# Joining the self-attention, the third norm, the routing and the feed-forward network of a transformer block into one program

## The chip, the cores and the metric

The kernel runs on one core of one Trainium2 chip. The metric is the device time of one execution in microseconds (us). A core has five engines that matter here: TensorE (PE; its weight loads are PEld), VectorE (DVE), ScalarE (ACT), GpSimd (POOL) and SyncE (SP, which issues transfers). Each runs its own list of instructions in order, and they wait for each other through semaphores.

## The reference

2048 tokens of 512 features go through three residual layers, each behind a norm without scale and bias:

```python
x = x + cross_attention(layernorm(x), ctx)          # 64 sequences of 32 queries, 257 keys, 16 heads
x = x + differential_attention(layernorm(x))        # 8 heads of 2 x 128; softmax(A1) - lam * softmax(A2)
x = x + ffn(layernorm(x))
def ffn(xf):
    one_hot = top-1 of softmax(xf @ gate_w.T)                       # 2 experts
    masked = xf[None] * one_hot.T[:, :, None]                       # rows of the other expert are zero
    h = relu(masked @ w1[e] + b1[e])                                # e = 0, 1; hidden 2048
    routing = sum_e (h @ w2[e] + b2[e])
    return routing + relu(xf @ sw1 + sb1) @ sw2 + sb2
```

A row that an expert does not get still adds relu(b1) @ w2 + b2 of that expert. That is the same row for all tokens, and the kernel calls it the idle row of the expert.

## The kernel before, in words

Every large product is made of three passes (`three_pass`, L105): an operand is split into a high part and the rest (names ending in `_hi` and `_lo`), and hi·hi, hi·lo and lo·hi are accumulated. A product of 512 tokens by 512 features is 48 matmuls of 128x512. ScalarE makes the high part, VectorE or GpSimd the rest.

The work is a chain of programs (`nc.Block`), and each program has one instruction list per engine, written out by hand. The first norm and the queries are `block_a`. `block_bc` (L366) loops over 32 pairs of sequences of the cross-attention and then over the 32 stages of the self-attention: 8 heads, 4 groups of 512 tokens each (`c_stage`, once per engine). In stage n the engines project group n, score it, and finish earlier groups: `c_attend(n-1)`, and `c_output(n-2)`, the product with the head's part of Wo, which VectorE scales and adds to `x_res` (`c_add`, L1197). The head's weights are loaded and split in the same stages.

Then the semaphores are cleared, all engines meet, and `block_d` (L1504) runs four programs one after the other. (1) The third norm, class `Norm` under the name n3, with the square root on ScalarE, 64 transposes (`n_turned`), the splits `x_t_hi` and `x_t_lo`, and the gate's products; GpSimd adds the summed b2 rows to `x_res` (L1582). (2) `shared_ffn` under the name s0 runs chunk 0 of the shared expert over 4 groups (`s_hid_ps`, `s_out_ps`; 512 of the 2048 hidden features are a chunk). Beside it run the routing on VectorE, 16 scatters of rows to the experts' slots (L1715, with a reload of the rows per group, L1700), and the 32 idle sums (`idle_sum`, L1752), each of which adds one tile of w2 scaled by relu(b1). (3) The routed program: the slots are 5 groups (the last one half as wide) by 4 chunks (`r_turned`, `r_hid_ps`, `r_out_ps`); chunks are gathered by expert through indirect transfers, and the results go to `out_slots`. (4) `shared_ffn` under the name s1 runs the other three shared chunks, fetches the routed rows (L2038) and adds them.

In all of them a `Hidden` stage computes four tiles m: product, relu on VectorE (L1355), high part on ScalarE (L1360), rest on GpSimd (L1364); the product of group n runs ahead of the output of group n-1, so that TensorE has work while the other engines finish the hidden tiles. At a program's first product and after its last one there is no such cover.

Of the kernel before, what the change touches and what calls it, by code (L numbers as in the profile page):

```python
# [29 lines left out]
P = 128  # L30
D = 512
# [28 lines left out]
SHARED0 = 2 * CHUNKS_PER_EXPERT  # L60
SLOT_CONST_COLS = [(0, TILES), (TILES, TILES + GROUPS), (TILES + GROUPS, TILES + GROUPS + CHUNKS_PER_EXPERT)]
# [51 lines left out]
class Norm:  # L113
# [72 lines left out]
    def vector_lo(self, dve, g, hi, lo):  # L186
        for s in range(GT):
            dve.wait_ge(self.hi_ready, g * GT + s + 1)
            dve.tensor_tensor(lo(s), self.turned[s % 2][:, :, :], f32(hi(s)), ALU.subtract).then_inc(self.lo_ready, 1)

# [175 lines left out]
def block_bc(nc, at, pb, sem, io, x, ident, cos_k, sin_k, key_last, value_last, weights, ctx_raw, ctx_loaded):  # L366
# [12 lines left out]
    own_head = at("own_head", [P, RG])  # L379
    keys_last = at("keys_last", [P, KT * 2, RG])  # L380
    main_max = at("main_max", [P, 2, RG])
    row_max = at("row_max", [P, 2, RG])
    neg_max = at("neg_max", [P, 2, RG])
    row_sum = at("row_sum", [P, 2, RG])
    last_above = at("last_above", [P, 2, RG])
    last_exp = at("last_exp", [P, 2, RG])
    row_total = at("row_total", [P, 2, RG])
    row_inv = at("row_inv", [P, RG, 2])
    p_last = at("p_last", [P, RG, 2])
# [3 lines left out]
    heads_main = at("heads_main", [P, RG, 2, TQ])  # L393
    heads_t = at("heads_t", [P, RG, P])
    heads_hi, heads_lo = at("heads_hi", [P, RG, P], F32R), at("heads_lo", [P, RG, P], F32R)

# [37 lines left out]
    ln_var_all = at("ln_var_all", [P, TILES])  # L434
    ln_var = at("ln_var", [P, TILES])
    ln_mean = at("ln_mean", [P, TILES])
    ln_rstd = at("ln_rstd", [P, TILES])
    EARLY, LATE = slice(0, TILES - GT), slice(TILES - GT, TILES)
    LN_STEPS = 3
# [10 lines left out]
    c_heads = attention[:, :, 0:2 * DH]  # L450
    c_scores = attention[:, :, 2 * DH:2 * DH + 2 * TQ].rearrange("p j (i k) -> p i j k", k=TQ)
# [63 lines left out]
    c_x_added = sem("c_x_added")  # L515
    STEPS = 5
# [41 lines left out]
    with nc.Block() as block:  # L558
        @block.sync
        def _(sp):  # L560
# [35 lines left out]
            c_load(sp, "o", w_o_raw, 0)  # L596
            for h in range(HEADS - 1):
# [6 lines left out]
                c_load(sp, "o", w_o_raw, h + 1)  # L604

        @block.gpsimd
        def _(gp):
# [33 lines left out]

            def c_rms(n):
# [3 lines left out]
            def c_stage(n, h, g, next_head):  # L646
                if next_head:
                    c_split_lo(gp, "qk", w_qk_raw, w_qk, h + 1)
                if n >= 1:
                    c_rms(n - 1)  # L650
                if next_head:
                    c_split_lo(gp, "v", w_v_raw, w_v, h + 1)

# [4 lines left out]
            c_stages(c_stage)  # L658
            c_rms(LAST)

        @block.scalar
        def _(act):
# [85 lines left out]

            def c_stage(n, h, g, next_head):
# [5 lines left out]
                if n in (1, 2):  # L755
                    ln_hi(n + 1, range(GT))
                c_proj_out(n, 2)
# [3 lines left out]
                if next_head:  # L761
                    c_split_hi(act, "qk", w_qk_raw, w_qk, h + 1)
                c_proj_out(n, 4)
# [39 lines left out]
            for f in range(2):  # L803
                c_out_hi(LAST - 1, f)
            c_heads_out(LAST)
            for f in range(2):
                c_out_hi(LAST, f)
            c_squares_of(LAST)

        @block.tensor  # L810
        def _(pe):
# [173 lines left out]

            def c_stage(n, h, g, next_head):
# [4 lines left out]
                if n in (1, 2):  # L991
                    pe.wait_ge(c_heads_read, n - 1)
                    pe.wait_ge(c_above_ready, n)
                    ln_turn(n + 1, range(GT))
                c_project(n, h, g, 2)
                c_project(n, h, g, 3)
                c_project(n, h, g, 4)
                if n in (1, 2):
                    pe.wait_ge(ln_lo_ready, GT * (n + 2))
                if n >= 1:  # L1000
# [42 lines left out]
            c_output(LAST - 1, HEADS - 1, lambda s: (c_proj_read, 6 * LAST + 5 + s))  # L1043
            c_attend(LAST)
            c_turn_out(LAST)
# [1137 lines left out]
```

## Time and profile before

| what | us |
|---|---|
| median of 3 runs (lowest, highest) | 2713.67 (2712.58, 2717.04) |
| the profiled execution: its time | 2711.98 |
| its span, from first to last instruction | 2710.2 |
| TensorE busy in it | 2569.7 (95%) |
| VectorE, ScalarE, GpSimd busy | 1192.9, 830.3, 833.7 |

TensorE is busy almost all the time, so the profile is read for the places where it is not. In the profile PE is a matmul, PEld a weight load, PEclk the granted clock of TensorE as a share of full speed; L12 is line 12 of the kernel; an arrow in `out<-in` points from what is read to what is written. Times within the span start at 0 with its first instruction.

### The profile page before, as it was taken

The numbers are of one execution on the slowest core, as the hardware profiler recorded it, in microseconds if no ns is written. First come the engines' busy times: TensorE is split into PE (matmuls) and PEld (weight loads), VectorE is DVE, ScalarE is ACT, GpSimd is POOL, SyncE is SP. The second block draws the span as 40 slices with busy tenths as digits, with TensorE's granted clock in tenths as the row PEclk, the third lists the DMA queues.
The fourth block names the chain that finished last, engine by engine and source line by source line (L and its number), as shares of the span: only waits on it lengthen the run. The fifth ranks groups of instructions, "written<-read, shape, count | busy, mean of one in ns | idle before, by whom it ended". The sixth has DMA issues, their size and how long they took to land. (4 is left out here: it accounts for less than half of the span.)

```text
span 2710.2 us, 50709 instructions
## 1 busy us (share of the span) xinstructions
PE 2569.7 (95%) x21584; PEld 2135.3 (79%) x21584; DVE 1192.9 (44%) x2276; ACT 830.3 (31%) x1835; POOL 833.7 (31%) x573
## 2 busy tenths in 40 slices
PE   4899999999999999999999999984979999989999
PEld 3778888888888888888888888873768888868887
DVE  6355555555555565323232333236533444342333
ACT  2134333343433334333332333332113233221110
POOL 2653343434344350101110110103523333434222
PEclk8799999999999999999999999997989999999999
DMA  4211111111111101000000000004632333241002
GB/s 177 82 51 52 35 52 35 37 50 35 52 35 51 38 18 48 25 9 32 25 24 17 24 32 9 1 1 175 222 121 94 124 124 109 102 155 56 31 0 93
DMA packets 70575, 166.29 MB, mean 61 GB/s; under 512 B 21600, under 2 KB 22112, under 8 KB 63200
## 3 DMA queue, kind: packets, MB, share of 16 engines
q1 hardware_dynamic: 61040, 109.89, 12.1%
q0 software_dynamic: 9408, 54.53, 5.7%
q8 instruction: 101, 1.65, 0.3%
q14 instruction: 26, 0.21, 0.0%
HBM read 142.91 MB, written 26.21 MB: 62 GB/s over the span
## 5 line engine op out<-in xcount | busy, mean ns | idle before, releaser
L618 POOL TENSOR_TENSOR sin_b<-sin_b,sin_k 128x512 f32<-128x512 f32 x128 | 199.2, 1556 | 508.8 <-DVE sin_b L1067 508.8
L109 PE MATMUL proj<-ctx_hi,wk_hi 128*128 128x512 f32 x512 | 203.0, 396 | 9.8 <-DVE ctx_lo L1052 9.8
L665 ACT ACTIVATE values<-proj 128x512 f32<-128x512 f32 x128 | 78.4, 613 | 433.3 <-PE proj L109 433.3
L644 POOL TENSOR_TENSOR c_rms_inv<-c_mean_sq,neg_half 128x4 f32<-128x4 f32 x32 | 32.3, 1008 | 581.1 <-DVE c_mean_sq L1160 581.1
L109 PE MATMUL proj<-wv_hi,ctx_hi 128*128 128x512 f32 x512 | 203.4, 397 | 0.0
L109 PE MATMUL proj<-xt_hi,w_qk_hi 128*128 128x512 f32 x512 | 202.8, 396 | 0.4 <-issue 0.4
L109 PE MATMUL proj<-ctx_lo,wk_hi 128*128 128x512 f32 x512 | 200.3, 391 | 0.0
L109 PE MATMUL proj<-ctx_hi,wk_lo 128*128 128x512 f32 x512 | 200.2, 391 | 0.0
L109 PE MATMUL proj<-xt_hi,w_qk_lo 128*128 128x512 f32 x512 | 199.7, 390 | 0.0
L109 PE MATMUL proj<-wv_hi,ctx_lo 128*128 128x512 f32 x512 | 199.6, 390 | 0.0
L109 PE MATMUL proj<-wv_lo,ctx_hi 128*128 128x512 f32 x512 | 199.6, 390 | 0.0
L109 PE MATMUL proj<-xt_lo,w_qk_hi 128*128 128x512 f32 x512 | 199.4, 389 | 0.0
L1364 POOL TENSOR_TENSOR r_hidden_lo<-r_relu,r_hidden_hi 128x512 fp32r<-128x512 f32 (+1 forms) x80 | 122.2, 1531 | 220.3 <-ACT r_hidden_hi L1360 219.9
L723 ACT ACTIVATE qk<-proj 128x512 f32<-128x512 f32 x128 | 76.6, 598 | 361.5 <-PE proj L109 361.5
L1197 DVE SCALAR_TENSOR_TENSOR x_res<-proj,c_rms_inv,x_res 128x512 f32<-128x512 f32 x128 | 96.1, 751 | 170.9 <-PE proj L109 170.9
L611 POOL TENSOR_TENSOR ctx_lo<-ctx_raw,ctx_hi 128x512 fp32r<-128x512 f32 x124 | 169.1, 1392 | 0.0
L1064 DVE TENSOR_TENSOR cos_b<-proj,cos_k 128x512 f32<-128x512 f32 x128 | 88.4, 690 | 157.7 <-PE proj L109 157.7
L676 ACT ACTIVATE probs<-attention,neg_max 128x256 f32<-128x256 f32 x256 | 118.7, 490 | 125.7 <-DVE last_above L1085 125.7
L109 PE MATMUL proj<-w_v_hi,xt_hi 128*128 128x256 f32 x512 | 148.1, 289 | 0.0
L109 PE MATMUL proj<-w_v_lo,xt_hi 128*128 128x256 f32 x512 | 144.9, 283 | 0.0
L109 PE MATMUL proj<-w_v_hi,xt_lo 128*128 128x256 f32 x512 | 144.7, 283 | 0.0
L1057 DVE TENSOR_TENSOR keys<-cos_b,sin_b 128x512 f32<-128x512 f32 x128 | 124.8, 975 | 38.1 <-POOL sin_b L618 38.0
(276 smaller groups left out, 6320.7 us busy)
## 6 DMA issues: line engine op xcount, KB each, us to landing
ctx_raw<-in_ctx_main_dram SPq DMA_DIRECT2D x32, 1024.0 KB, 5.6
w_qk_raw<-in_w_qk_dram SPq DMA_DIRECT2D x8, 1024.0 KB, 4.8
w_raw<-in_w_dram SPq DMA_DIRECT2D x8, 1024.0 KB, 4.8
idle_w<-in_w_dram SPq DMA_DIRECT2D x32, 256.0 KB, 3.5
x_res<-in_x_dram SPq DMA_DIRECT2D x4, 1024.0 KB, 11.9
queries_dram<-queries SPq DMA_DIRECT2D x16, 256.0 KB, 2.0
q_pair<-queries_dram SPq DMA_DIRECT2D x32, 128.0 KB, 5.4
w_v_raw<-in_w_v_dram SPq DMA_DIRECT2D x8, 512.0 KB, 3.2
```

Of the source, the lines that this page charges most:

```text
L109: mm = pe.matmul(out, a, b, start=start and n == 0, stop=stop and n == len(passes) - 1)
L611: gp.tensor_tensor(ctx_lo[par][:, k, :], ctx_raw[par][:, k, :], f32(ctx_hi[par][:, k, :]), ALU.subtract)\
L618: gp.tensor_tensor(part, part, sin_k[:, 0:TKM].unsqueeze(1).broadcast_to([P, 2, TKM]), ALU.mult)\
L644: gp.tensor_tensor(c_rms_inv[:, :], c_mean_sq[:, :], neg_half[:, 0:GT], ALU.pow).then_inc(c_rms_ready, 1)
L665: act.activation(values[par][:, m, :], proj[m % 2][:, :], ACT.Copy).then_inc(v_ready, 1)
L676: ins = act.activation(probs[b][:, r, :], scores[:, r, b, :], ACT.Exp, bias=neg_max[:, b, r:r + 1], scale=X_SCALE, accum_out=row_sum[:, b, ...
L723: act.activation(dst, proj[m % 2][:, :], ACT.Copy).then_inc(c_proj_read, 1)
L1057: dve.tensor_tensor(keys[:, t, :, :], cos_part[t % 2][:, :].rearrange("p (b k) -> p b k", k=TKM), sin_part[t % 2][:, :].rearrange("p (b k) ...
L1064: dve.tensor_tensor(cos_part[t % 2][:, :].rearrange("p (b k) -> p b k", k=TKM), proj[t % 2][:, :].rearrange("p (b k) -> p b k", k=TKM), co ...
L1197: dve.scalar_tensor_tensor(x[:, g * GT + s, :], proj[s % 2][:, :], c_rms_inv[:, s:s + 1], x[:, g * GT + s, :], ALU.mult, ALU.add).then_inc ...
L1364: gp.tensor_tensor(self.split[i][1][:, m, 0:width], self.relu[m % 2][:, 0:width], f32(self.split[i][0][:, m, 0:width]), ALU.subtract)\
```

## The change

`block_bc` and `block_d` become one program, `block_bcd`. Nothing is cleared and no barrier stands between the self-attention and the end, and all tiles of the feed-forward network are laid over tiles that the attention no longer uses.

- The idle rows: 32 tiles of w2 and 3 rows of b2 are summed in stages 1 to 28 of the self-attention, one on VectorE in each stage and two in every fourth. SP loads the tiles (two buffers) between the heads' weights. The rows of b2 are folded into the idle rows, so the four additions on GpSimd go.
- SP fills the slots' array (`xn_slots`) in the first head and not in the program of the third norm.
- Third norm: in the last head `c_add` also takes the statistics of each tile. Variances, 1/sqrt (GpSimd's power in place of ScalarE's square root), the normed rows, the transposes and the splits go group by group into stages 30 and 31 and what follows them.
- First shared products: hidden tiles of groups 0 and 1 (`f_hidden(0)`, `f_hidden(1)`) stand between the last two `c_output`; the gate follows; the routing, the scatters and the gathers run beside the shared outputs of groups 0 to 2. Only two of the four groups are reloaded for the scatters.
- From there one loop: `f_hidden(n); f_output(n-1)` for n = 4 to 35, through the routed groups and the three other shared chunks without a program's end, so that `shared_output(3)` stands behind the first routed hidden tiles and the first shared hidden tiles ahead of the last routed output.

The core of the diff. SP's loads of the idle tiles:

```diff
+            def load_idle(i):
+                if i >= 2:
+                    sp.wait_ge(idle_step, i)
+                if i < IDLE_TILES:
+                    sp.dma_start(idle_w2[i % 2][:, :], io["w2"][i // HT, :, i % HT, :]).then_inc(idle_loaded[i % 2], 16)
...
                 c_load(sp, "v", w_v_raw, h + 1)
+                for i in range(2):
+                    load_idle(HEAD_IDLE * h + i)
                 sp.wait_ge(c_w_lo["o"], h + 1)
                 c_load(sp, "o", w_o_raw, h + 1)
+                for i in range(2, HEAD_IDLE):
+                    load_idle(HEAD_IDLE * h + i)
```

GpSimd after the last stage:

```diff
+            c_rms(LAST - 1)
...
+            f_lo(0, (0, 1))
+            group_rstd(2)
             c_rms(LAST)
+            f_lo(0, (2, 3))
+            group_rstd(3)
+            f_lo(1)
+            f_lo(2, (0,))
+            gp.wait_ge(slots_ready, 1)
+            gp.wait_ge(slots_filled, 16 * 2)
+            scatter(1, (0, 1))
+            f_lo(2, (1,))
+            scatter(1, (2, 3))
+            f_lo(2, (2,))
+            scatter(0, (0, 1))
+            f_lo(2, (3,))
+            scatter(0, (2, 3))
+            gp.wait_ge(ln_turn_done, LN3 + TILES)
+            scatter(3, range(GT))
+            scatter(2, range(GT))
```

TensorE after the last stage:

```diff
             c_attend(LAST)
+            pe.wait_ge(c_proj_read, 6 * LAST + 5)
+            f_hidden(0, (0,))
+            pe.wait_ge(c_proj_read, 6 * LAST + 6)
+            f_hidden(0, (1,))
+            c_output(LAST - 1, HEADS - 1, lambda s: (hid.relu_ready, s + 1))
             c_turn_out(LAST)
-            c_output(LAST, HEADS - 1, lambda s: (c_x_added, 4 * LAST - 1 + s))
+            ln3_turn(1)
+            pe.wait_ge(c_x_added, 4 * LAST - 1)
+            f_hidden(0, (2,))
+            pe.wait_ge(c_x_added, 4 * LAST)
+            f_hidden(0, (3,))
+            c_output(LAST, HEADS - 1, lambda s: (hid.relu_ready, s + 3))
+            pe.wait_ge(ln_lo_ready, LN3 + 2 * GT)
+            ln3_turn(2)
+            pe.wait_ge(c_x_added, 4 * LAST + 3)
+            f_hidden(1, (0,))
+            pe.wait_ge(c_x_added, 4 * LAST + 4)
+            f_hidden(1, (1, 2))
+            pe.wait_ge(ln_lo_ready, LN3 + 3 * GT)
+            ln3_turn(3)
+            f_hidden(1, (3,))
...
+            shared_output(2, (0,))
+            pe.wait_ge(idle_read, 1)
+            for s in range(GT):
+                turn_slots(0, s)
+                if s + 1 < GT:
+                    shared_output(2, (s + 1,))
+            for n in range(GROUPS, STAGES):
+                f_hidden(n)
+                f_output(n - 1)
+            f_output(STAGES - 1)
```

VectorE: the addition of an output, a stage, and the lines after the last stage:

```diff
             def c_add(n, g):
...
+                    if n >= (HEADS - 1) * GROUPS:
+                        dve.wait_ge(c_x_added, 4 * n + s + 1)
+                        dve.bn_stats(ln_stats[:, g * GT + s, :], x[:, g * GT + s, :]).then_inc(ln_stats_ready, 1)
...
             def c_stage(n, h, g, next_head):
+                steps = idle_steps(n)
...
+                if n == LAST:
+                    ln3_lo(0)
+                    group_variances(1)
+                    normed3(1)
                 if g == 1:
                     c_split_o(h)
+                for i in steps[:-1]:
+                    idle_sum(i)
                 c_maxima(n)
                 c_combine(n)
                 if n >= 1:
                     c_mean_squares(n - 1)
+                for i in steps[-1:]:
+                    idle_sum(i)
+                if n == LAST - 1:
+                    group_variances(0)
+                    normed3(0)
...
+            for f in range(2):
+                c_out_lo(LAST - 1, f)
+            dve.wait_ge(b1_loaded, 32)
+            f_relu(0, (0, 1))
+            c_add(LAST - 1, GROUPS - 2)
+            group_variances(2)
+            c_mean_squares(LAST)
+            for f in range(2):
+                c_out_lo(LAST, f)
+            normed3(2)
+            ln3_lo(1)
+            f_relu(0, (2, 3))
+            c_add(LAST, GROUPS - 1)
+            group_variances(3)
+            ln3_lo(2)
+            normed3(3)
+            f_relu(1, (0,))
+            w2.split_lo(dve, 0)
+            f_relu(1, (1, 2))
+            ln3_lo(3)
```

## Rows read from the trace of the kernel before

**Rows 1.** Windows: us, PE, PEld, DVE, ACT, POOL busy (instructions), PEclk, DMA, GB/s.

```profile
1200.00:1786.90 586.90, 586.90 (x5370) 504.64 (x5368) 180.22 (x369) 200.71 (x449) 65.88 (x36) 1.00 0.06 19
...
1786.90:2049.40 262.50, 200.69 (x996) 155.29 (x994) 127.18 (x239) 57.91 (x102) 89.10 (x61) 0.88 0.40 142
1837.50:1896.90 59.40, 26.20 (x128) 15.14 (x128) 38.19 (x79) 15.60 (x28) 25.18 (x8) 0.68 0.54 200
1995.00:2006.00 11.00, 4.35 (x18) 2.27 (x18) 2.76 (x4) 2.99 (x5) 0.00 (x0) 0.71 0.03 8
2420.00:2450.40 30.40, 20.79 (x74) 16.16 (x73) 7.62 (x9) 3.20 (x4) 9.71 (x10) 0.83 0.48 156
```

**Rows 2.** TensorE's waits, 1786.9 to 2049.4: total us, times, longest.

```profile
PE n_turned L178 <- DVE x_t_lo L189: 21.2, 5, 10.9
PE n_turned L178 <- DVE n_xn L164: 12.2, 1, 12.2
PE proj L109 <- DVE out_t_lo L1171: 7.3, 2, 3.9
```

**Rows 3.** Chain of waits, 2049 to 2100: start, us, what.

```profile
2049.38 10.88 PE r_hid_ps L109 x48
...
2092.24 0.44 PE r_turned L1935 x4
```

**Rows 4.** Chain of waits, 2400 to 2460.

```profile
2424.85 8.04 PE r_out_ps L109 x24
...
2448.28 1.29 POOL s_hidden_lo L1364
```

**Rows 5.** VectorE's groups, 1811.4 to 2049.4: busy us, mean ns | idle before.

```profile
L1328 DVE TENSOR_TENSOR w_lo<-w_raw,w_hi 128x2048 fp32r<-128x2048 f32 x5 | 11.4, 2290 | 7.4 <-ACT w_hi L1324 7.4
...
L189 DVE TENSOR_TENSOR x_t_lo<-n_turned,x_t_hi 128x512 fp32r<-128x512 f32 x16 | 10.5, 686 | 7.4 <-ACT x_t_hi L184 7.4
L148 DVE BATCH_NORM_STATS2 n_stats<-x_res 128x6 f32<-128x512 f32 x16 | 9.9, 678 | 2.2 <-PEq L2117 1.5 <-DMA xn_rows_dram<-n_xn 0.7
L164 DVE TENSOR_SCALAR n_xn<-x_res,n_mean,n_rstd 128x512 f32<-128x512 f32 x16 | 8.0, 561 | 0.1
L1197 DVE SCALAR_TENSOR_TENSOR x_res<-proj,c_rms_inv,x_res 128x512 f32<-128x512 f32 x8 | 6.0, 751 | 10.6 <-PE proj L109 10.6
```

**Rows 6.** GpSimd's groups, 1837 to 2006.

```profile
L1364 POOL TENSOR_TENSOR s_hidden_lo<-s_relu,s_hidden_hi 128x512 fp32r<-128x512 f32 x16 | 21.2, 1326 | 19.7 <-ACT s_hidden_hi L1360 19.5
L1715 POOL DMA_INDIRECT xn_slots_dram<-rows_now,slots x16 | 18.6, 1165 | 4.4 <-issue 4.4
```

**Rows 7.** DMA issues: count, KB each, median us to landing.

```profile
idle_w<-in_w_dram SPq DMA_DIRECT2D x32, 256.0 KB, 3.5
...
rows_now<-xn_slots_dram SPq DMA_DIRECT2D x4, 1024.0 KB, 5.6
...
xn_slots_dram<-rows_now,slots POOLq DMA_INDIRECT x16, 4.1
```

**Rows 8.** Timeline at a change of head: start, us, engine, line, operation.

```profile
1225.30 1.01 POOL L644 TENSOR_TENSOR c_rms_inv<-c_mean_sq,neg_half 128x4 f32<-128x4 f32 x1 [3.62 <-DVE c_mean_sq L1160]
...
1225.53 1.29 DVE L1171 TENSOR_TENSOR out_t_lo<-turned,out_t_hi 128x512 fp32r<-128x512 f32 x2 [0.32 <-ACT out_t_hi L738]
...
1228.05 0.39 PE L109 MATMUL proj<-w_o_hi,out_t_hi 128*128 128x512 f32 x1
```

**Rows 9.** VectorE's groups, 1200 to 1786.9 (24 stages).

```profile
L1164 DVE TENSOR_REDUCE c_neg_max<-attention 128x8 f32<-128x256 f32 x24 | 10.2, 424 | 182.4 <-PE attention L937 182.4
```

**Rows 10.** Timeline in the cross-attention: one GpSimd and one VectorE instruction.

```profile
1012.61 4.60 POOL L534 TENSOR_TENSOR w_qk_lo<-w_qk_raw,w_qk_hi 128x2048 fp32r<-128x2048 f32 x1
1012.69 5.07 DVE L1057 TENSOR_TENSOR keys<-cos_b,sin_b 128x512 f32<-128x512 f32 x1 [1.17 <-POOL sin_b L618]
```

**Rows 11.** Windows, columns as in rows 1: two short stretches with waits.

```profile
1815.10:1819.10 4.00, 4.00 (x11) 3.17 (x12) 0.75 (x1) 0.00 (x0) 0.00 (x0) 0.57 0.00 0
2380.00:2389.10 9.10, 6.53 (x52) 6.04 (x50) 6.63 (x9) 2.52 (x3) 2.77 (x2) 1.00 0.31 115
```

More of the change, by code:

```diff
@@ new lines, in block_bcd @@
+    relu = [at(f"relu{i}", [P, GROUP], over="cos_k", past=i * 4 * GROUP) for i in range(2)]
+    idle_w2 = [at("idle_w2_0", [P, D], over="q_pair0"), at("idle_w2_1", [P, D], over="heads_t")]
+    triangle, ones = at("d_triangle", [P, P], over="q_pair0"), at("d_ones", [P, P], over="q_pair0", past=4 * P)
+    idle_row = at("idle_row", [P, D], over="q_pair0")
+    gate_rows = [at(f"gate_rows{i}", [2, GROUP], over="inv_t", past=i * 4 * GROUP) for i in range(2)]
+    gate_raw = at("gate_raw", [P, KT, 2], over="ln_stats")
@@ new lines, in shared_output @@
+            def shared_output(n, tiles=range(GT)):
+                pe.wait_ge(w2.lo_ready, set_of(n) + 1)
+                pe.wait_ge(hid.lo_ready, HT * n + HT)
+                for s in tiles:
+                    i = GT * shared_at(n) + s
+                    if i < 2:
+                        pe.wait_ge(ln_lo_ready, LN3 + TILES)
+                    else:
+                        pe.wait_ge(s_added, i - 1)
+                    if n == GROUPS + ROUTED and s < 2:
+                        pe.wait_ge(r_out_read, GT * GROUPS + s + 1)
+                    three_pass(pe, attention[:, s % 2, :], hid.terms(n, s, w2)).then_inc(s_out_done, 1)
@@ new lines, in _ @@
+            shared_output(0, (1, 2, 3))
+            pe.wait_ge(d_loaded, 16 * 3)
+            pe.wait_ge(ones_set, 1)
+            pe.wait_ge(sums_ready, 1)
+            pe.matmul(rank_ps, triangle[:, :], takes1[0][:, :], start=True, stop=False)
+            pe.matmul(rank_ps, ones[:, :], takes1[1][:, :], start=False, stop=True).then_inc(rank_done, 1)
+            pe.wait_ge(gate_read, GROUPS)
+            f_hidden(2)
+            shared_output(1)
+            f_hidden(3)
+            pe.wait_ge(slots_ready, 1)
@@ new lines, in _ @@
+            pe.matmul(idle[0], ones[:, :], idle_acc[0][:, :], start=True, stop=True).then_inc(idle_done, 1)
+            pe.matmul(out_bank, ones[:, :], idle_acc[1][:, :], start=True, stop=True).then_inc(idle_done, 1)
+            shared_output(2, (0,))
+            pe.wait_ge(idle_read, 1)
+            for s in range(GT):
+                turn_slots(0, s)
+                if s + 1 < GT:
+                    shared_output(2, (s + 1,))
+            for n in range(GROUPS, STAGES):
+                f_hidden(n)
+                f_output(n - 1)
@@ new lines, in f_relu, with shared_add @@
+            def f_relu(n, ms=range(HT)):
+                place = routed_at(n)
+                for m in ms:
+                    if place is None:
+                        bias = b1_all[:, SHARED0, :] if n < GROUPS else b1_shared[:, shared_at(n) // GROUPS, :]
+                    else:
+                        bias = b1_slots[:, place[0], place[1], :]
+                    hid.vector_relu(dve, n, m, bias, width_of(n))
+            def shared_add(n, tiles=range(GT)):
+                for s in tiles:
+                    i = GT * shared_at(n) + s
+                    rows = x[:, (shared_at(n) % GROUPS) * GT + s, :]
+                    dve.wait_ge(s_out_done, i + 1)
+                    dve.tensor_tensor(rows, attention[:, s % 2, :], rows, ALU.add).then_inc(s_added, 1)
@@ L1777, in vector_beside, with route_sums @@
                 chained(dve.tensor_copy(takes1[0][:, 1:TILES + 1], second[:, :]))
[L1778 to L1779 removed]
+            def route_sums(spans, now):
+                for d in spans:
                     old, new = takes1[now], takes1[1 - now]
```

1165 lines of the change are left out of this document (536 added, 629 removed).

## The prediction

> **What bounds the kernel now.** I read first the windows, then in the stretches where TensorE is not full its waits and the chain of waits, then the groups of VectorE and GpSimd there. In the self-attention TensorE is busy for all of 586.9 us at a clock of 1.00: 24 stages of 24.45 us [rows 1]. The reader is to see that nothing but TensorE's own work sets the time there, and that a change can gain only where TensorE is not full. That is so from the last stage to the first routed output, 1786.9 to 2049.4: of 262.5 us TensorE is busy 200.7, at a clock of 0.88, and in the third norm (1837.5 to 1896.9) 26.2 of 59.4 us at 0.68; it is so again where the slots are turned (4.35 of 11.0) and at the end of the routed program (20.8 of 30.4) [rows 1]. The waits name the causes: the third norm's rows and splits hold up the transposes, 21.2 and 12.2 us, and the attention's last output waits for its split, 7.3 us [rows 2].
>
> **Size of the pot.** A full product of 48 matmuls takes 10.88 us in the chain, so a matmul is 0.227, and four transposes 0.44 [rows 3]. TensorE's work in the 262.5 us at that rate: stage 31, 24.5; `c_output` of stages 30 and 31, 24 matmuls each, 10.9; 88 transposes (64 of the norm, 8 of the attention's output, 16 of slots), 22 times 0.44 = 9.7; the gate, 48 matmuls, 10.9; a shared chunk, 8 products, 87.0; two routed hidden products and one output, 32.6; the last attend, gate turns, ranks and idle rows, 4.8 (an estimate, 4 to 6). Sum 180.4, so 82.1 us are idleness or low clock. From 2420.0 to 2450.4 the work is 24 matmuls of the last routed output (5.4, shown at 8.04 with a low clock [rows 4]) and 48 of a half-idle first shared product (10.9): 16.3 of 30.4 us, 14.1 lost. What holds it is a row of waits after the routed output that ends in a GpSimd split at 2448.28 [rows 4]. The pot is 82.1 + 14.1 = 96.2 us. The new order does the same products, so the gain is the pot less the waits that stay.
>
> **What stays, in the order of the new program.** Durations are those of VectorE's and GpSimd's groups [rows 5, 6] where no other is named.
> (a) Stage 31 begins with transposes of the third norm's group 0. VectorE makes its normed rows at the end of stage 30, after some 0.9 us of small variance operations (an estimate: six operations on four columns at about a fifth of a full one's 0.75), 1.0 us of GpSimd's power (as c_rms_inv [rows 8]) and 4 x 0.56 = 2.2. `c_out_lo` of the next output stands behind it on VectorE. Two projected tiles cover a part; I take 2.5 of the 4.1 as lost.
> (b) The last attend follows its scores without a stage between: 0.8.
> (c) Behind `c_output(30)` VectorE does four additions and statistics, 4 x (0.75 + 0.68 + 0.1) = 6.1, variances 0.9, two splits 1.4, rows of group 2 2.2, splits of group 1 4 x 0.69 = 2.7 and a relu 0.75: 14.0 against TensorE's 12.2 to the same point (rest of the output 4.1, transposes 2.6, hidden tiles 5.5). Lost 1.5 to 1.8, taken as 1.5.
> (d) `f_hidden(1)` behind the splits of groups 2 and 3: 1.0. The gate's hand-overs through ScalarE: 0.7.
> (e) The first slots are turned after 16 scatters on GpSimd at 1.165 and 0.28 of issue (4.4/16) each, three relu rests of 1.33 between them, the last scatter's 4.1 to land and the load's 5.6 [rows 7]: 23.1 + 4.0 + 9.7 = 36.8 us from the moment the slots are known. I put that moment 2 us behind the start of `f_hidden(2)`, since the counts and slots are VectorE's first work beside it. TensorE has from that start three products, the idle rows and a quarter of an output, 32.6 + 0.5 + 2.7 = 35.8, so 33.8 from the moment. I take the difference, 3.
> (f) The splits of the slots ahead of the first routed product: 1.4. (g) At the first routed output, w1's next split (2.29) ahead of an addition, mostly covered: 0.8.
> Sum of (a) to (g): 2.5 + 0.8 + 1.5 + 1.0 + 0.7 + 3 + 1.4 + 0.8 = 11.7.
> Clock and hand-overs: after one wait the trace shows 4 us at 0.57, about 1.7 lost, but after two waits of over 1 us around 2380 the clock stays 1.00 [rows 11]. I take two such drops, 3.4, and 1.1 for hand-overs: 4.5. Gain 96.2 - 11.7 - 4.5 = 80.0. From the profiled execution's own 2711.98 that gives **2632**; the median of the runs, 2713.67, is 1.7 above it and lies inside the range. If none stays, 2615.8; if each of (a) to (g) doubles, 2643.7. The likeliest case alone: 2622 to 2645.
>
> **What I cost at nothing, and its cover.** The 35 idle sums of 0.75 to 0.8 us each go into 28 stages, where VectorE waits 182.4 us before 24 maxima, 7.6 a stage [rows 9]. A tile's load takes 3.5 us and has a stage, 24.45, to do it [rows 1, 7]; at the ends of a head several tiles are asked for and two buffers hold them, so a sum could be asked for before its tile, only if the head's weights ahead of it on SP's queue come late. If that cover is gone, the load's 3.5 us come into each stage. The fill of the slots' array moves from the norm into the first head, on SP behind an idle load; the next thing on that queue is the next head's weights, a head away. What the change leaves out (GpSimd's bias additions, a reload of two groups, the square root's table) was in the 82.1 already. The eight fetches of routed rows ahead of the end stand on GpSimd ahead of one relu rest; their 8 x 1.25 = 10 us (0.95 + 0.30 before) have an output's 10.88 beside them.
>
> **Where the two-input rule could speak against it.** In the cross-attention a VectorE addition of two SBUF tiles took 5.07 us while GpSimd ran a 4.60 us subtraction begun just before it [rows 10], and its group is far shorter otherwise. An idle sum reads two SBUF tiles too, and stands just where c_rms_inv runs 1.01 us on GpSimd; in the 7 stages that change heads, the output's split then ends at 1225.30 + 1.01 + 0.80 + 1.29 = 1228.40, and the product that needs it began at 1228.05 [rows 8]. That is 0.35 in 7 stages, 2.5 us, and the time would be 2634.5.
> The Trainium skill, page "SBUF — State Buffer", section "Who interferes with whom", states that a VectorE instruction with two SBUF inputs contends with a GpSimd instruction that reads SBUF, and that the later one blocks for the whole of the other. The trace agrees in rows 10; by that rule the sum would be the 2634.5.
>
> **The rivals.**
> 1. The forecast, 2632: chance 0.62. For it: the work, the pot and the cover are rows.
> 2. The idle sum is blocked behind GpSimd at the head changes, 2634.5 as worked out: 0.06. Against it: the sum stands behind the mean squares, and only 0.35 us is at stake.
> 3. VectorE is the bound in the last head. From the last attend to the gate I count for it 38 us (ten additions and relus of 0.75, eight statistics of 0.68, sixteen splits of 0.69, eight rows of 0.56, a weight split of 2.29, small ones) against TensorE's 39. If the two alternate and don't overlap in two thirds of that, 26 us more stay: 2658. For it: the chain norm, transposes, splits, product of each group is long. Against it: products of another group stand between. 0.12.
> 4. The change does not do what it says at the end of the routed part: the wait moves to the next product instead, since the last gather (5.5 us) and the splits of the last chunk still come one after the other. All of the 14.1 stays: 2646. 0.08.
> 5. The clock: six waits left, each followed by some 4 us at half speed, 12 us: 2644. For it, the 0.57 [rows 11]; against it, the 1.00 of the same group. 0.07.
> 6. Slower: the idle loads come late, and each of 28 stages waits 3.5 us for its tile, because VectorE's maxima stand behind the sum: 28 x 3.5 = 98, more than the gain of 80; the time would be about 2730. It decides from 80 / 28 = 2.9 us a stage. Against it: 3.5 us have 24.45 to land, and the queue ahead is short. 0.03.
> 7. No waits stay, 2618: 0.02.
>
> **How the numbers follow.** The forecast's own range is 2622 to 2645; cases 2, 4 and 5 lie in it or just above, and case 3 reaches to 2658. With 2619 below, for waits fewer than I count, 2619 to 2658 leaves out half of case 3, case 6 and 7 and the edges of the first: under 2 in 10. A change within 0.2% (5.4 us, about what a measurement of this kernel can tell) would need cases 3, 4 and 5 at once: 0.01. Slower is case 6: 0.03. Faster 0.96.
>
> **What would show it.** The first routed hidden product starts at 1933 to 1937 and not at 2006.03 as now (the end of the slots' stretch [rows 1]); the first shared hidden product at about 1816; the gate at about 1858; the last scatter before about 1913. No gap stands between the routed and the shared part, PEclk is near 1.0 from there, and the self-attention's stages still take 24.45 us. The prediction is wrong if a stage of the self-attention grows (case 6, or 2 by little), if TensorE waits for x_t_lo or the additions more than some 8 us in the last head (case 3), or if the slots come later than I count in (e): each us there is one of the time.

## The result, and the profile after

The changed kernel takes 2630.98 us (median of 4 runs, 2630.39 to 2631.53) against 2713.85 (4 runs): ratio 0.9693, 95% interval 0.9676 to 0.971. Its profiled execution took 2631.53, with a span of 2629.4, so 80.45 us less than the profiled execution before; 80.0 were forecast.

The windows of the changed kernel, with the columns of [rows 1]: 24 stages of the self-attention, the stretch from the last stage to the first routed output, the turning of the first slots within it, and the routed program's end.

```profile
1200.00:1786.90 586.90, 586.90 (x5360) 504.28 (x5359) 200.82 (x405) 201.30 (x455) 75.71 (x36) 1.00 0.09 32
1787.80:1983.10 195.30, 186.59 (x1010) 147.63 (x1009) 97.12 (x205) 54.06 (x97) 66.76 (x54) 0.99 0.26 92
...
1922.00:1937.50 15.50, 11.67 (x52) 9.53 (x53) 7.69 (x9) 4.12 (x6) 1.12 (x2) 0.89 0.32 114
2334.80:2369.70 34.90, 33.99 (x169) 28.41 (x170) 15.37 (x15) 12.15 (x14) 15.05 (x13) 1.00 0.34 121
```

The first line answers to the first of [rows 1]: TensorE is still busy all the time, while VectorE is busy 20.6 us more (200.8 against 180.2) and GpSimd 9.8 more. So the idle sums are there and cost nothing. The second answers to the 262.5 us of [rows 1]: TensorE was idle or slow in 82 of those, and now 8.7 us are idle at a clock of 0.99. The third shows where the clock still falls, at the first slots. Of the 82.1 us that the prediction counted as lost there, 61.8 were idle time (262.5 less 200.7, [rows 1]) and the other 20.3 low clock and hand-overs; now they are 8.7 and 4.4.

TensorE's waits in the changed kernel from 1787.8 to 1983.1, columns as in [rows 2]:

```profile
PE turned L1485 <- DMA xn<-xn_slots_dram: 2.6, 1, 2.6
PE proj L113 <- DVE out_t_lo L1705: 1.5, 1, 1.5
PE proj L113 <- issue: 1.5, 1, 1.5
PE proj L113 <- DVE relu L248: 1.2, 2, 0.9
PE attention L113 <- DVE x_res L1892: 0.9, 1, 0.9
PE attention L1344 <- DVE c_attn_t L1724: 0.6, 1, 0.6
PE proj L113 <- DVE gate_lo L2016: 0.4, 1, 0.4
```

The 21.2 and 12.2 us for the third norm's splits and rows are gone, and what is left is the list that was forecast as (a) to (g). The 1.2 us for the relus are 0.9 for (c) and 0.4 for (d), and the 1.5 put down to "issue" stands between the last turn of the slots and the first routed product, where (f) was expected. The chain of waits, with the columns of [rows 3], from the first hidden tiles to the slots and at the routed program's end:

```profile
1818.74 7.04 PE proj L113 x30
...
1859.96 5.71 PE proj L113 x24
...
1884.48 2.89 PE proj L113 x12
...
1887.49 0.75 DVE relu L248
...
1891.18 0.19 DVE w_index L1955
...
1891.66 1.21 POOL xn_slots_dram L934
...
1914.54 2.67 DMA xn_slots_dram<-xn,slots
1917.35 6.89 DMA xn<-xn_slots_dram
1924.38 1.09 PE turned L1485 x4
...
1937.50 11.18 PE proj L113 x48
...
2347.38 5.74 PE attention L113 x24
2353.12 11.13 PE proj L113 x48
2364.26 5.44 PE attention L113 x24
2369.70 10.88 PE proj L113 x48
```

The first line begins with the first shared hidden tiles, the second with the gate, the third with `f_hidden(2)`. At the slots the chain runs through transfers: the last scatter, the load, then the first turn. At the routed program's end, from 2347.38 on, it is TensorE alone: the last routed output (5.44) stands behind 48 matmuls of the shared expert and waits for nothing, where [rows 4] show a row of waits.

Four points of the two traces can be laid beside each other, since the same instruction stands there. They give the account of the change:

| stretch | before | after | gain |
|---|---|---|---|
| start to the maxima of stage 30 (c_neg_max) | 1783.23 | 1785.37 | -2.1 |
| from there to the end of the first routed output | 266.15 | 197.11 | 69.0 |
| from there to the routed output that starts at 2401.69, after: 2334.76 | 352.3 | 352.3 | 0.0 |
| from there to the second shared hidden product (2450.40, after: 2369.70) | 48.7 | 34.9 | 13.8 |
| from there to the end of the span | 259.8 | 259.7 | 0.1 |

### The profile page after: what moved, and what is told of

The parts are those of the page before. It is cut to its first block, busy times and chain, and to the rows that moved or that the text cites. A ratio compares the mean times of both kernels' runs of the same rounds, so it can differ in the third digit from the quotient of the medians.

```text
span 2629.4 us, 50503 instructions
## 1 busy us (share of the span) xinstructions
PE 2551.5 (97%) x21584; PEld 2124.8 (81%) x21584; DVE 1185.8 (45%) x2279; ACT 825.1 (31%) x1829; POOL 825.6 (31%) x566
## 4 chain that ended last, share of the span: by engine, by line
PE 89%; DVE 3%; ACT 1%; POOL 1%; issue 1%; DMA 0%; DVEq 0%; SPq 0%; ACTq 0%
PE proj L113 66%; PE attention L113 12%; PE attention L1252 2%; PE attention L1241 2%; PE turned L113 2%; PE turned L1265 1%; PE turned L1354 1%; DVE w_lo L224 1%; PE attention L1330 1%; PE attention L1344 1%; ACT w_hi L220 1%; POOL xn_slots_dram L934 1%; DVE relu L248 0%; PE turned L1234 0%; DMA xn<-xn_slots_dram 0%
## 5 line engine op out<-in xcount | busy, mean ns | idle before, releaser
L257 POOL TENSOR_TENSOR hidden_lo<-relu,hidden_hi 128x512 fp32r<-128x512 f32 (+1 forms) x144 | 211.6, 1474 | 404.4 <-ACT hidden_hi L253 404.0
L253 ACT ACTIVATE hidden_hi<-relu 128x512 fp32r<-128x512 f32 (+1 forms) x144 | 87.6, 608 | 538.4 <-DVE relu L248 538.4
L113 PE MATMUL attention<-w_hi,hidden_hi 128*128 128x512 f32 x544 | 215.5, 396 | 6.8 <-DVE w_lo L224 4.2
L903 POOL TENSOR_TENSOR c_rms_inv<-c_mean_sq,neg_half 128x4 f32<-128x4 f32 x32 | 44.1, 1377 | 537.9 <-DVE c_mean_sq L1694 537.9
L113 PE MATMUL attention<-w_lo,hidden_hi 128*128 128x512 f32 x544 | 212.4, 390 | 0.0
L113 PE MATMUL attention<-w_hi,hidden_lo 128*128 128x512 f32 x544 | 212.2, 390 | 0.0
```

What stands on the lines that cost most here:

```text
L113: mm = pe.matmul(out, a, b, start=start and n == 0, stop=stop and n == len(passes) - 1)
L253: act.activation(self.split[n % 2][0][:, m, 0:width], self.relu[m % 2][:, 0:width], ACT.Copy).then_inc(self.hi_ready, 1)
L257: gp.tensor_tensor(self.split[n % 2][1][:, m, 0:width], self.relu[m % 2][:, 0:width], f32(self.split[n % 2][0][:, m, 0:width]), ALU.subtract)\
```

## The experiments

Each kernel is the changed one with one edit; "both orders" has two, and "changed, once more" has none. The diffs are shortened, "..." marks a cut, and where one engine's list is shown the others' lists are changed to fit. Stage 0 to 30 is the time between the first and the 31st row of c_neg_max (VectorE's maxima of a stage), "rest" that from the 31st to the end of the span. The split is needed because the code ahead of stage 0 is the same in all kernels and yet puts stage 0 at 1051.6 to 1055.5 us, so that the whole time says less than the rest.

| kernel | median us (runs) | stage 0 at | stage 0 to 30 | rest |
|---|---|---|---|---|
| before | 2714.11 (9) | 1053.3 | 729.9 | 927.0 |
| changed | 2630.98 (4) | 1055.5 | 729.9 | 844.0 |
| changed, once more | 2629.63 (5) | 1053.1 | 729.9 | 842.6 |
| no idle sums | 2630.43 (2) | 1054.0 | 730.1 | 842.6 |
| idle sums four times | 2670.40 (2) | 1054.7 | 771.1 | 843.9 |
| sums at their old place | 2632.31 (2) | 1051.6 | 730.1 | 848.2 |
| last routed output first | 2636.74 (2) | 1052.9 | 729.9 | 851.7 |
| first hidden tiles late | 2635.32 (2) | 1052.5 | 729.9 | 850.3 |
| slots turned at once | 2634.39 (2) | 1052.5 | 729.9 | 849.0 |
| no cover behind the routed tiles | 2633.64 (2) | 1053.5 | 729.9 | 849.7 |
| rows behind the split | 2627.32 (2) | 1052.4 | 729.9 | 842.6 |
| slots later | 2625.44 (2) | 1052.0 | 729.9 | 839.3 |
| norm behind the stages | 2640.04 (2) | 1055.2 | 729.9 | 853.0 |
| both orders | 2623.49 (5) | 1054.0 | 729.9 | 837.4 |

The rest of the changed kernel differs by 1.4 us between its two profiles, so differences of the rest are given against both. The difference arises at the slots. These are two windows as far behind stage 30, of the first and of the second profile, and TensorE's wait for the slots in the second:

```profile
1917.00:1941.00 24.00, 19.92 (x85) 15.32 (x84) 9.57 (x12) 6.05 (x8) 5.82 (x5) 0.93 0.51 176
1914.70:1938.70 24.00, 19.82 (x91) 15.31 (x90) 9.89 (x12) 6.69 (x9) 6.13 (x6) 1.00 0.51 176
```

```profile
PE turned L1485 <- DMA xn<-xn_slots_dram: 2.7, 1, 2.7
```

The same code with the same wait is followed by a drop of the granted clock in one profile (2.6 us of waiting, clock 0.93) and by none in the other (2.7 us, 1.00).

**No idle sums.**

```diff
     def idle_steps(n):
 
-        if n > HEADS * GROUPS - GROUPS:
-            return ()
...
+        return ()
...
             def load_idle(i):
+                return
```

> The 35 idle sums and their loads are left out of the changed kernel (the two idle rows are then zero). Theory: they cost nothing in the self-attention, because VectorE waits for TensorE there: the time stays at 2631 within 1 us and a stage at 24.54 us. Rival (a load comes late, or a two-input sum blocks the split behind it): it falls by 2.5 us or more.

Measured: 2630.43 against 2630.98 and 2629.63. The 30 steps take 730.1 and 729.9 us. The 35 sums and their loads cost nothing that can be measured, and the rival of a sum blocked at each change of head, 2.5 us, falls.

**Idle sums four times.**

```diff
+                        for r in range(3):
+                            if r == 2:
+                                dve.wait_ge(own_head_set, extra[0])
+                            extra[0] += r < 2
+                            dve.scalar_tensor_tensor(relu[r % 2][:, :], idle_w2[i % 2][:, :], scale, idle_acc[e][:, :],
+                                                     ALU.mult, ALU.add).then_inc(own_head_set, 1)
+                        extra[0] += 1
                         ins = dve.scalar_tensor_tensor(idle_acc[e][:, :], idle_w2[i % 2][:, :], scale, idle_acc[e][:, :],
                                                        ALU.mult, ALU.add)
```

> Each of 30 idle sums of w2 is done four times on VectorE (three go to a dead tile), 2.25 us more in a stage. Theory: what hides a sum is the gap between the end of the output's split and the product that needs it, which is 1.92 us behind one sum in a plain stage and 0.97 at a change of head; so 0.33 us is lost in a plain stage and 1.28 in each of 7, together 10 to 16 us. Rival (VectorE's idle time of 7.6 us a stage hides it all): under 1 us.

Measured: the stages take 41.2 us more. Eighteen plain stages grow by 0.57 each, six stages behind a change of head by 3.6 to 6.4, 5.1 on average. That the cover is the gap between the output's split and the product that needs it, and not VectorE's idle time, holds; the sizes were wrong, 0.57 in place of 0.33 and 5.1 in place of 1.28. The timelines of VectorE and GpSimd in this kernel at such a change, and the windows and TensorE's wait there:

```profile
1233.88 1.45 POOL L903 TENSOR_TENSOR c_rms_inv<-c_mean_sq,neg_half 128x4 f32<-128x4 f32 x1 [3.63 <-DVE c_mean_sq L1694]
1235.30 2.83 POOL L720 TENSOR_TENSOR w_v_lo<-w_v_raw,w_v_hi 128x1024 fp32r<-128x1024 f32 x1
```

```profile
1233.71 2.20 DVE L1754 SCALAR_TENSOR_TENSOR relu<-idle_w,relu_b,idle_acc 128x512 f32<-128x512 f32 x3
1235.83 2.85 DVE L1757 SCALAR_TENSOR_TENSOR idle_acc<-idle_w,relu_b,idle_acc 128x512 f32<-128x512 f32 x1
1238.60 1.28 DVE L1705 TENSOR_TENSOR out_t_lo<-turned,out_t_hi 128x512 fp32r<-128x512 f32 x2
```

```profile
1227.40:1239.90 12.50, 9.39 (x56) 8.06 (x56) 8.94 (x15) 6.52 (x16) 7.10 (x3) 1.00 0.02 4
1239.90:1257.20 17.30, 17.07 (x169) 14.13 (x170) 5.77 (x9) 1.79 (x3) 0.00 (x0) 0.90 0.32 120
```

```profile
PE proj L113 <- DVE out_t_lo L1705: 3.3, 1, 3.3
```

The fourth sum takes 2.85 us in place of 0.75, because GpSimd's split of the next head's weights (2.83) began half a microsecond before it. The output's split behind it comes 2.1 us later for that, TensorE waits 3.3 us, and the clock of the stretch behind it is 0.90, another 1.7. These 2.1 and 1.7 on top of the 1.28 expected make 5.1.

**Sums at their old place.**

```diff
+            def late_sum(times):
+                for _ in range(times):
+                    late_sums[0] += 1
+                    dve.wait_ge(idle_step, late_sums[0])
+                    dve.scalar_tensor_tensor(idle_acc[0][:, :], idle_acc[1][:, :], neg_half[:, 0:1], idle_acc[0][:, :],
+                                             ALU.mult, ALU.add).then_inc(idle_step, 1)
...
                     hid.vector_relu(dve, n, m, bias, width_of(n))
+                    late_sum((1, 1, 2)[n] if n < 3 else 0)
...
                     dve.tensor_tensor(rows, attention[:, s % 2, :], rows, ALU.add).then_inc(s_added, 1)
+                    late_sum(2 if n < 2 else 0)
```

> The sums go from the self-attention back to where they were, 32 of them behind the relus and additions of the first shared chunk's groups 0 to 2, on VectorE alone (no loads, and on dummy values: the idle rows are not the reference's). Theory: 8 of them stand in the stretch where VectorE feeds TensorE, at 0.75 us each 6 us, the rest is mostly hidden: 5 to 9 us slower. Rival (it was the sums' move that made the gain): 20 us or more. Rival (VectorE has room there too): under 1 us.

Measured: the rest is 4.2 to 5.5 us longer, the lower end of what was expected or just under it. So moving the sums is worth some 5 of the 83 us, without their loads, which this kernel leaves out; 24 us of VectorE's work there are mostly hidden even beside the routing.

**Last routed output first.**

```diff
             for n in range(GROUPS, STAGES):
-                f_hidden(n)
-                f_output(n - 1)
+                if n == GROUPS + ROUTED:
+                    f_output(n - 1)
+                    f_hidden(n)
+                else:
+                    f_hidden(n)
+                    f_output(n - 1)
```

VectorE's and ScalarE's splits of the last w2 go ahead of the first shared relu for it, ScalarE's behind a wait for the routed output before the last.

> At the routed program's end the last routed output is put ahead of the first shared hidden tiles again, in one program. Theory: the order is the gain there: the last gather of 5.5 us and the splits of 1.8 and 2.3 are in view again, 6 to 9 us slower, and the granted clock dips. Rival (the cut between programs, not the order, cost the 14 us): under 1 us. Rival (all of it is order): 13 us or more.

Measured: 7.7 to 9.1 us longer. The chain of waits of this kernel shows where:

```profile
2345.50 5.45 DMA w_raw<-in_w_dram,w_index
...
2351.03 1.92 ACT w_hi L220
...
2352.97 2.30 DVE w_lo L224
...
2355.31 8.62 PE attention L113 x24
2363.94 21.76 PE proj L113 x96
```

The last gather and its splits are in view again, a wait of 4.8 us, and the output behind it takes 8.62 in place of 5.44. That is the pattern of [rows 4]. The stretch of the account's fourth line takes 42.6 us here, 48.7 in the kernel before and 34.9 in the changed one, so the order holds 7.7 of the 13.8 us. The other 6.1 went with the cut and what stood at it. TensorE's waits of the kernel before from 2395 to 2460 have two rows that this kernel has not:

```profile
PE s_hid_ps L109 <- PEq L1864: 3.1, 1, 3.1
PE s_hid_ps L109 <- DVE s_relu L1355: 1.7, 1, 1.7
```

The first is put down to the routed program's `nc.Block` (L1864), on PE's sequencer (PEq); the relu stands behind eight fetches and a relu's rest on GpSimd [rows 4]. Here 96 matmuls run on.

**First hidden tiles late.**

```diff
-            pe.wait_ge(c_proj_read, 6 * LAST + 5)
-            f_hidden(0, (0,))
-            pe.wait_ge(c_proj_read, 6 * LAST + 6)
-            f_hidden(0, (1,))
-            c_output(LAST - 1, HEADS - 1, lambda s: (hid.relu_ready, s + 1))
+            c_output(LAST - 1, HEADS - 1, lambda s: (c_proj_read, 6 * LAST + 5 + s))
             c_turn_out(LAST)
             ln3_turn(1)
-            pe.wait_ge(c_x_added, 4 * LAST - 1)
-            f_hidden(0, (2,))
-            pe.wait_ge(c_x_added, 4 * LAST)
-            f_hidden(0, (3,))
-            c_output(LAST, HEADS - 1, lambda s: (hid.relu_ready, s + 3))
+            c_output(LAST, HEADS - 1, lambda s: (c_x_added, 4 * LAST - 1 + s))
+            pe.wait_ge(c_x_added, 4 * LAST + 3)
+            f_hidden(0, (0,))
+            pe.wait_ge(c_x_added, 4 * LAST + 4)
+            f_hidden(0, (1, 2, 3))
```

The relus, high parts and rests of these tiles move behind the last output's additions, splits and rows on the other engines too.

> The hidden tiles of group 0 go behind the attention's last two outputs instead of between them; all else is as in the changed kernel. Theory: they were the cover of the last two output splits and additions, so the waits of 3.4 and 3.9 us of the kernel before come back ahead of the two outputs, and the clock dips: 6 to 9 us longer from stage 30 to the end. Rival (VectorE is the bound there anyway, and the order of TensorE's work is without effect): under 1.5 us.

Measured: 6.3 to 7.7 us longer. TensorE's waits of this kernel for the output's split are 5.0 us in three places (1.5 in one above), and 1.7 for an addition. The cover is what the theory says, but the split's waits that come back, 3.5, are less than the 7.3 of [rows 2]. Up to the gate TensorE waits 7.7 us in place of 3.7; part of the remaining loss is the clock behind the first of the waits that came back:

```profile
1817.90:1823.10 5.20, 5.20 (x16) 4.12 (x17) 2.04 (x3) 1.61 (x8) 0.00 (x0) 0.67 0.00 0
```

**Slots turned at once.**

```diff
-            shared_output(2, (0,))
+            shared_output(2)
             pe.wait_ge(idle_read, 1)
             for s in range(GT):
                 turn_slots(0, s)
-                if s + 1 < GT:
-                    shared_output(2, (s + 1,))
```

> The four tiles of the first slots are turned one behind the other after the shared output of group 2, and not between its tiles. Theory: the turns then show their splits, some 2.1 us each and 9 in all as before, but the output's three other tiles cover the 2.6 us of waiting for the slots and the turns' own share: 1 to 3 us longer. Rival (the interleaving made the whole gain there): 6 us or more. Rival (the slots' landing decides, so that the order is free): under 0.5 us.

Measured: 5.0 to 6.4 us longer, more than the theory's 1 to 3 and about the rival's 6, which this run does not exclude. TensorE's waits of this kernel from 1050 to its end, and a window on the first routed product:

```profile
PE turned L1485 <- DVE xs_lo L1969: 5.3, 6, 1.4
PE attention L113 <- DVE x_res L1890: 4.4, 4, 1.7
```

```profile
1938.00:1958.00 20.00, 19.13 (x76) 15.32 (x76) 6.49 (x7) 4.34 (x5) 7.09 (x6) 0.91 0.28 101
```

The splits cost 4.2 more than the 1.1 of the changed kernel, and the wait of 2.6 for the slots goes, as expected. What was left out are a new wait of 1.7 for an addition, which stands behind w1's split on VectorE, and the clock of 0.91 behind the four waits, 1.8 us in 20 (in the changed kernel 1.00 from the first routed product on).

**No cover behind the routed tiles.**

```diff
+            f_output(GROUPS - 1)
             for n in range(GROUPS, STAGES):
                 f_hidden(n)
-                f_output(n - 1)
+                if n > GROUPS:
+                    f_output(n - 1)
```

> The shared output of group 3 goes ahead of the first routed hidden tiles, as at the cut between the programs before. Theory: it was the cover of the split of the second routed w1, and the wait of 5.7 us before the second routed hidden tiles comes back with a clock dip, less the 1.5 and 0.9 us of waits that it now covers: 4 to 7 us longer. Rival (that wait went with the cut between programs): under 1 us.

Measured: 5.7 to 7.1 us longer, and one new row in TensorE's waits of this kernel:

```profile
PE proj L113 <- DVE w_lo L224: 5.7, 1, 5.7
```

The kernel before had this wait at the same product and of the same 5.7 us.

**Rows behind the split.**

```diff
                     c_out_lo(n - 2, 0)
                     c_out_lo(n - 2, 1)
+                    if n == LAST:
+                        normed3(0)
                     c_add(n - 2, (n - 2) % GROUPS)
...
                     group_variances(0)
-                    normed3(0)
```

> In stage 31 VectorE makes the third norm's rows of group 0 behind the split of the output of group 29 instead of ahead of it. Theory: the wait of 1.5 us in stage 31 is the split's place in VectorE's order, and it goes: 1.5 us shorter, stage 31 at 26.5 us. Rival (the rows are then late for the transposes): 0 or longer.

Measured: stage 31 takes 26.3 us (28.1), the wait of 1.5 for out_t_lo is gone from the list, and the rest is 0 to 1.4 shorter. The 1.4 is the like comparison: the clock at the slots falls in this profile too, as in the first of the changed kernel and not in the second. (a) was therefore the split's place in VectorE's list. Of the 3.57 us by which stage 31 of the changed kernel is longer than 24.54, 1.75 is the 16 transposes that moved there, and 1.8 went with this edit.

**Slots later.**

```diff
-            shared_output(2, (0,))
+            shared_output(2, (0, 1))
             pe.wait_ge(idle_read, 1)
             for s in range(GT):
                 turn_slots(0, s)
-                if s + 1 < GT:
-                    shared_output(2, (s + 1,))
+                shared_output(2 + (s + 2) // GT, ((s + 2) % GT,))
             for n in range(GROUPS, STAGES):
                 f_hidden(n)
-                f_output(n - 1)
+                if n == GROUPS:
+                    shared_output(n - 1, (2, 3))
+                else:
+                    f_output(n - 1)
```

> One more tile of shared output stands ahead of the turning of the first slots, and two tiles of the shared output of group 3 between the last turns. Theory: the wait for the slots (2.6), for their last split (1.5) and for the addition (0.9) go, the split of the next w1 shows by about 1: 4 to 6 us shorter from stage 30 to the end. Rival (the waits are moved, and the split of w1 costs them again): within 1 us.

Measured: 3.3 to 4.7 us shorter, at the lower edge of what was expected or short of it. TensorE's waits of this kernel from 1910 to 1960 are two:

```profile
PE attention L113 <- DVE x_res L1894: 1.2, 1, 1.2
PE proj L113 <- DVE w_lo L224: 0.3, 1, 0.3
```

The waits for the slots and for their last split are gone, and the window of 1914 to 1938 has a clock of 1.00. So has the second profile of the changed kernel, so the clock is not the edit's doing, and the like comparison is the 3.3.

**Norm behind the stages.** The variances, rows and splits of groups 0 and 1 go from stages 30 and 31 to behind them, on every engine:

```diff
                 if n == LAST:
-                    ln3_lo(0)
-                    group_variances(1)
-                    normed3(1)
...
-                if n == LAST - 1:
-                    group_variances(0)
-                    normed3(0)
...
             dve.wait_ge(b1_loaded, 32)
-            f_relu(0, (0, 1))
+            group_variances(0)
+            group_variances(1)
+            normed3(0)
+            normed3(1)
             c_add(LAST - 1, GROUPS - 2)
```

> The third norm of groups 0 and 1 goes out of stages 30 and 31 to behind them; the statistics stay in the additions. Theory: some 9 us of VectorE's work (variances 1.8, rows 4.5, splits 2.7) then stand in the stretch where VectorE and TensorE are even, and the transposes wait for them; less the 1.5 us of wait in stage 31: 8 to 14 us longer from stage 30 to the end. Rival (the norm's place in the last head is most of the gain): 25 us or more. Rival (hidden tiles of another group cover it there too): under 3 us.

Measured: 9.0 to 10.4 us longer, with 4.0 us of waiting for xt_lo, the row that had led [rows 2] with 21.2 for all four groups. The place in the last head matters, and is no more than an eighth of the gain by itself. The edit also puts the hidden tiles of group 0 behind the output of stage 30, and the output's split is waited for by 2.0 us as in "first hidden tiles late", so the two costs overlap.

**Both orders**, and the changed kernel once more.

> Both changes of order in one kernel, the third norm's rows behind the split in stage 31 and the slots turned later. Theory: they touch different waits, so their gains add: 5 to 8 us below the changed kernel, about 2624. Rival (the later one takes up what the earlier one gave): 3 us or less.

> The changed kernel once more, beside the others on the same chip. Theory: the 2 us by which its first profile came later to the first stage of the self-attention are chance, since that code is the same: stage 0 scores at 1052 to 1054 us, and from stage 30 to the end 844 us again. Rival (a longer program costs a later start): stage 0 at 1055 or later again.

Measured: 2623.49 (2622.48 to 2625.15) against 2629.63 (2627.87 to 2632.37), five runs each on one chip: 6.1 us less, and the two spreads don't touch. The edits add up: the rest is 5.2 below the second profile of the changed kernel, where "slots later" alone gave 3.3 and stage 31 is 1.8 shorter again. In that second profile stage 0 comes at 1053.1, in the middle of the others, so the 2.1 us of the account's first line come and go with the same code.

## Why the prediction was right, step by step

The forecast was 2632 and the time 2630.98. The mechanism holds: TensorE's work stays, the waits at the seams go, and those that remain were named beforehand. The closeness of the number is in part luck: the sizes named below were off by up to 5 us, and most of them cancel.

- **The pot.** 82.1 + 14.1 us were counted as lost. Of the 14.1, 13.8 came back. Of the 82.1, 69.0 came back, and 13.1 stayed where 16.2 were forecast (11.7 for (a) to (g), 4.5 for clock and hand-overs).
- **The waits that stay.** Forecast and measured: (a) 2.5, 1.5; (b) 0.8, 0.6; (c) 1.5, 0.9; (d) 1.7, 0.7; (e) 3.0, 2.6; (f) 1.4, 1.5; (g) 0.8, 0.9. Sum 11.7 and 8.7, which is all of TensorE's idle time in the stretch. (e) was the largest in both, and "slots later" showed that it was there for the order's sake. (a) came at the output's split behind the norm's rows, not at the transposes, which waited for nothing.
- **Inside (e)** three sizes were off, and their sum came out by luck. The slots were known about 6.5 us behind the start of `f_hidden(2)` (1884.48 to about 1891), not 2, since its first relu (1887.49) stands ahead of them on VectorE. From there the scatters and the load took about 33 us, until 1924.4, not 36.8, mainly since a scatter takes 0.98 us in the mean here and 1.165 was taken. TensorE's work from that start took 37.3, not 35.8.
- **The clock and hand-overs**, 4.5, were 13.1 - 8.7 = 4.4, but not with the parts assumed. Of the two drops the windows show one, at the slots (0.89 in 15.5 us, 1.7), and the second profile none; so hand-overs and whatever else is in the difference are 2.7 where 1.1 was taken.
- **The cover of the idle sums.** Stages take 24.54 us before and after (the prediction's 24.45 divided a window a little shorter than 24 stages by 24), and leaving the sums out changes nothing. Of the two covers named, the idle 7.6 us of [rows 9] isn't one: four times the sums need 2.25 us more and cost 41 us. The gap between the output's split and the product that needs it is the cover, 1.2 us in [rows 8].
- **A start that is 2.1 us later** was in no term. It is chance, and it brought the forecast nearer: 80.0 was forecast, 82.9 is the gain behind it, and the second profile of the changed kernel (2627.87) is 84.1 below the profile before.
- **The signs named beforehand** came. The first shared hidden tiles start at 1818.7 (1816 forecast), the gate at 1860.0 (1858), the last scatter at 1914.5 (1913), the first routed hidden product at 1937.5 (1933 to 1937); 2.1 of each is the later start.

The rivals: the blocked sum (2) fell, since the stages are unchanged at the changes of head; what it describes comes with more work, as the fourth sum shows. VectorE as the bound (3) fell, though the chain does run through it: from 1825.9 to 1860.0 the chain of the changed kernel runs almost all on VectorE, and yet TensorE is busy 47.4 of 49.6 us from 1788.4 to 1838.0 and 45.0 of 46.5 to 1884.5; VectorE itself is busy 33.6 of the 41.3 us from 1818.7 to 1860.0, where 38 were counted. The wait that moves at the routed program's end (4) fell: 0.1 us differ behind it. The clock (5) fell in this kernel, with one drop. Late loads (6) fell: VectorE waits for none. No waits (7) fell: 8.7 us stay. One sum beside the rivals does not follow: cases 3, 4 and 5 at once, 26, 14.1 and 12 us, would still have left a gain of 28 us, not a change within 5.4.

What the experiments put a price on is about half. Undone one at a time, five steps cost 7.7 to 9.1 (order at the routed end), 9.0 to 10.4 (norm in the last head), 6.3 to 7.7 (hidden tiles between the outputs), 5.0 to 6.4 (turns between tiles) and 5.7 to 7.1 (output behind the routed tiles); with the sums' place, 4.2 to 5.5, that is 38 to 46 of the 83 us, if they may be added; the norm's place and the hidden tiles overlap by some 2 us, so it is rather less. The others were not undone alone: the norm of groups 2 and 3 beside the hidden tiles, the gate among them, GpSimd's power in place of the square root, the b2 additions and two reloads that went, and the missing cuts themselves. That these hold the remaining 40 or so is inferred from the account and was not run, and how it is shared among them stays open.

## What to carry to other kernels

Where one engine sets the end and is idle only at the seams of programs, the gain of joining them can be counted beforehand: the seam's length less the work of that engine in it, less the waits that the new order leaves, each worked out from the engine that feeds it. Here that gave 80.0 against 82.9, with single terms much further off than their sum. Work that is moved onto an engine beside a busy one is covered by the gap between what that engine makes next and the product that needs it, not by its idle time. After the join, look once more at the list of waits: two edits of order, found there, gave 6 us more.

## What the runs showed of the hardware

A GpSimd power on four columns takes 1.01 us in [rows 8] and 1.45 in the changed kernel; the timeline there, of GpSimd and of VectorE, shows an idle sum of two SBUF tiles begun 0.17 us before it:

```profile
1227.41 1.45 POOL L903 TENSOR_TENSOR c_rms_inv<-c_mean_sq,neg_half 128x4 f32<-128x4 f32 x1 [3.63 <-DVE c_mean_sq L1694]
```

```profile
1227.24 0.75 DVE L1748 SCALAR_TENSOR_TENSOR idle_acc<-idle_w,relu_b,idle_acc 128x512 f32<-128x512 f32 x1
1227.91 1.28 DVE L1705 TENSOR_TENSOR out_t_lo<-turned,out_t_hi 128x512 fp32r<-128x512 f32 x2
```

Here the one that begins later, GpSimd, pays: 1.377 us in the mean over all 32 of them, 1.008 before. In the kernel with four sums GpSimd's split begins first, and VectorE's sum pays 2.1 us. The prediction's rival 2 had VectorE's sum blocked behind the power, the other way round.
The Trainium skill, page "SBUF — State Buffer", section "Who interferes with whom", states that the order of issue decides which of the two is blocked; the two rows agree.

After the wait for the slots the granted clock fell in one profile of the changed kernel and not in the other, with waits of 2.6 and 2.7 us and the same code.

The same first programs reached stage 0 anywhere from 1051.6 to 1055.5 us in 14 profiles of kernels that don't differ there. In the changed kernel's first profile a product of 48 matmuls behind the first norm's transposes, at 35.8 us, took 13.0 us, and 11.8 before; what sets this stays open.
